# A layer's weight moved from behind a product's sums into the product's operand

## The diff under test

W0 is multiplied into the operand of the first product. While row 0 runs, each of the 16 blocks of the operand is transposed on TensorE (T), copied to SBUF by ScalarE, multiplied by W0 on TensorE (M), copied back by ScalarE, and then used (U); the tuple MIXING fixes that order by hand. The sums of the first product are then the increment of x itself, channels by nodes, and `project` is gone. A second copy of x, laid out channels by nodes by the host, is loaded in four pieces between the blocks; VectorE adds the sums to it (`join`). For rows 0, 14 and 15 TensorE transposes the result for the norm (`lift`); for the other rows a VectorE transpose of squares and 16 small ScalarE copies (`laid`) do that, now ahead of the norm. `lay` is gone. The identity matrix moves from the constants to the first load, and the folding of the later weights to another place.

```diff
+WEIGHTS_LOAD, WEIGHTS_ROW, FOLD_LOAD = 150, 8, 185
+QUICK = (0, 14, 15)
+TURNED_X = {10: (0, 1), 25: (1, 4), 75: (4, 8), 150: (8, 16)}
+MIXING = (("T15", "T14", "M15", "T13", "M14", "T12", "M13", "M12", "U15", "U14", "U13",
+           "T11", "T10", "M11", "T9", "M10", "T8", "M9", "M8", "U12", "U11", "U10", "U9", "U8", "T7")
+          + tuple(x for k in range(7, 0, -1) for x in (f"T{k - 1}", f"M{k}", f"U{k}")) + ("M0", "U0"))
...
+            def y1_turned(i):
+                k = NB - 1 - i
+                act.wait_ge(m_turn, i + 1)
+                nc.scalar.copy(yt1(k), ps_t[i % 2]).then_inc(m_turned, 1)
+
+            def y1_mixed(i):
+                k = NB - 1 - i
+                act.wait_ge(m_mix, i + 1)
+                nc.scalar.copy(y13[:, k, :, :].rearrange("p k c -> p (k c)"), ps_m[i % 2]).then_inc(m_mixed, 1)
...
+            def join(row):
...
+                dve.wait_ge(e1_agg, row + 1)
+                step(row, 1, nc.vector.tensor_tensor(x1[:, row, :], x1[:, row, :], agg[:, :], ALU.add))
+                if row in QUICK:
+                    dve.sem_inc(e1_lift, 1)
+                    return
+                nc.vector.transpose(sq[:, :, :].rearrange("p k c -> p (k c)"), x1[:, row, :]).then_inc(e1_joined, 1)
...
             def norm(row):
...
-                step(1, nc.vector.tensor_tensor(x_row, x_row, ps_x, ALU.add))
...
-            def lay(row):
-                dve.wait_ge(y2_ready, row + 1)
-                nc.vector.transpose(sq[:, :, :].rearrange("p k c -> p (k c)"),
-                                    x1[:, row, :, :].rearrange("p k c -> p (k c)")).then_inc(x_lay, 1)
...
-            def project(row):
-                pe.wait_ge(e1_agg, row + 1)
-                if row == 0:
+            def y1_turn(i):
...
                     pe.wait_ge(x_in[0], 16)
-                for i in range(KT // 2):
+                if i >= 2:
+                    pe.wait_ge(m_turned, i - 1)
+                for c in range(KT // 2):
+                    two = y13[:, k, 2 * c:2 * c + 2, :].rearrange("p k f -> p (k f)")
+                    last = nc.tensor.transpose(ps_t[i % 2][:, c * P:(c + 1) * P], two, ident)
+                last.then_inc(m_turn, 1)
+
+            def lift(row):
+                pe.wait_ge(e1_lift, QUICK.index(row) + 1)
+                for c in range(KT // 2):
+                    last = nc.tensor.transpose(ps_x[:, 2 * c:2 * c + 2, :].rearrange("p k c -> p (k c)"),
+                                               x1[:, row, c * P:(c + 1) * P], ident)
+                last.then_inc(e1_out, 1)
+
+            def y1_mix(i):
+                k = NB - 1 - i
+                pe.wait_ge(m_turned, i + 1)
+                if i >= 2:
+                    pe.wait_ge(m_mixed, i - 1)
+                for c in range(KT // 2):
                     for side in SIDES:
-                        last = nc.tensor.matmul(ps_x[side, i * P:(i + 1) * P], agg[:, i * P:(i + 1) * P][:, side], w0,
+                        last = nc.tensor.matmul(ps_m[i % 2][side, c * P:(c + 1) * P], yt1(k)[:, c * P:(c + 1) * P][:, side], w0,
                                                 start=True, stop=True)
-                last.then_inc(e1_out, 1)
+                last.then_inc(m_mix, 1)
```

More of the change, by code:

```diff
@@ L23 @@
 BACKS = 4
-WEIGHTS_LOAD, WEIGHTS_ROW = 150, 8
+WEIGHTS_LOAD, WEIGHTS_ROW, FOLD_LOAD = 150, 8, 185
[4 more added lines that the diff above has]
+          + tuple(x for k in range(7, 0, -1) for x in (f"T{k - 1}", f"M{k}", f"U{k}")) + ("M0", "U0"))
 FIRST = ((15, 16), (12, 15), (8, 12), (0, 8))
-US = {"double": 3.46, "single": 1.74, "block": 2.49, "landing": 2.2, "project": 0.6, "turn": 0.6, "gates": 1.55,
-      "back": 0.45, "flush": 0.75, "norm": 3.6, "root": 0.5, "h": 0.8, "turned": 2.6, "lay": 0.6, "laid": 3.8, "unturn": 0.6, "spread": 3.8, "rest": 30.0, "reset": 0.5, "argument": 0.95,
+US = {"double": 3.46, "single": 1.74, "block": 2.49, "landing": 2.2, "join": 1.0, "lift": 0.5, "turn": 0.6, "gates": 1.55,
+      "back": 0.45, "flush": 0.75, "norm": 3.1, "root": 0.5, "h": 0.8, "turned": 2.6, "laid": 4.1, "unturn": 0.6, "spread": 3.8, "reset": 0.5, "argument": 0.95,
       "update": 0.95, "keep": 0.95, "tanh": 0.5, "state": 0.95, "y3": 0.5, "halves": 1.0, "hop": 0.2, "begin": 9.0, "inputs": 8.0}
@@ L80, in ended, with h, root, norm @@
         if product == 1:
-            self.step(at, "project", row)
+            def h(at):
+                self.later(at, "dve", "h", row, US["h"], lambda at: self.known[2].update({row: at}))
+            def root(at):
+                self.later(at, "act", "root", row, US["root"], h)
+            def norm(at):
+                self.later(at, "dve", "norm", row, US["norm"], root)
+            def join(at):
+                if row in QUICK:
+                    self.after_lift = norm
+                    self.step(at, "lift", row)
+                else:
+                    self.later(at, "act", "laid", row, US["laid"], norm)
+            self.later(at, "dve", "join", row, US["join"] - 0.5 * (row in QUICK), join)
         else:
@@ L99, in do_step @@
         after = self.free["pe"] + US["hop"]
[L100 to L109, removed]
+        if stage == "lift":
+            self.after_lift(after)
         elif stage == "back":
@@ L249, in run, with build @@
             self.free["pe"] = min((x for x in waits if now < x < NEVER), default=now)
-def build(nc, blocks, x, consts_in_, staged_in, out):
+def build(nc, blocks, x, turned_x, consts_in_, staged_in, out):
     f32 = mybir.dt.float32
@@ L280, in build @@
         part = sb("part", [P, NB, B])
-        x1w = sb("x1w", [P, NB * KT * C + 2 * C])
-        x1 = x1w[:, :NB * KT * C].rearrange("p (b k c) -> p b k c", b=NB, k=KT)
+        x1 = sb("x1", [P, NB, KT * C])
         y13 = sb("y13", [P, NB, KT, C])
[L286 to L293, removed]
+        front = sb("front", [P, NB * KT * C + 2 * C + P])
+        y2 = front[:, :NB * KT * C].rearrange("p (b k c) -> p b k c", b=NB, k=KT)
+        w0 = front[:, NB * KT * C:NB * KT * C + 2 * C]
+        ident = front[:, NB * KT * C + 2 * C:]
+        consts = sb("consts", [P, 2 * G])
+        wc = [consts[:, i * G:(i + 1) * G] for i in range(2)]
         bias = sb("bias", [P, 2, 5])
@@ L305, in build @@
         r = sb("r", [P, B // 2])
+        xn = r[:, :].rearrange("p (k c) -> p k c", c=C)
         z = [sb(f"z{i}", [P, B // 2]) for i in range(2)]
@@ L319, in build @@
         ps_y3 = ps[:, 3, B // 2:]
-        ps_x = ps[:, 3, :B // 2]
+        ps_x = ps[:, 3, :B // 2].rearrange("p (k c) -> p k c", c=C)
+        ps_t = [ps[:, i, :B // 2] for i in range(2)]
+        ps_m = [ps[:, i, :B // 2] for i in range(2, 4)]
         ps_f = ps[:, 0, :]
@@ L337, in x_rows @@
             lo, hi = FIRST[batch]
-            return x1[:, lo:hi, :, :].rearrange("p a k c -> p (a k) c")
+            return y2[:, lo:hi, :, :].rearrange("p a k c -> p (a k) c")
         def y1_rows(batch):
@@ L351, in spread, with yt1 @@
             return stat(batch, i).unsqueeze(2).to_broadcast([P, (hi - lo) * KT, C])
+        def yt1(k):
+            return part[:, 10 + k % 4, :B // 2]
         staged = mt_all[:, :, :].rearrange("p a b -> p (a b)")[:, :8 * C + 12]
@@ L362, in build @@
         flushed = sem("flushed")
+        xt_in = [sem(f"xt_in{i}") for i in range(len(TURNED_X))]
+        m_turn = sem("m_turn")
+        m_turned = sem("m_turned")
+        m_mix = sem("m_mix")
+        m_mixed = sem("m_mixed")
         x_in = [sem(f"x_in{b}") for b in range(len(FIRST))]
@@ L377, in build @@
         e1_agg = sem("e1_agg")
+        e1_joined = sem("e1_joined")
+        e1_lift = sem("e1_lift")
         e1_out = sem("e1_out")
@@ L383, in build @@
         y2_ready = sem("y2_ready")
-        x_lay = sem("x_lay")
         x_laid = sem("x_laid")
@@ L408, in _ @@
             for b, (lo, hi) in enumerate(FIRST):
-                end = hi * KT * C if b else NB * KT * C + 2 * C
-                sp.dma_start(x1w[:, lo * KT * C:end], x[:, lo * KT * C:end]).then_inc(x_in[b], 16)
+                end = hi * KT * C if b else NB * KT * C + 2 * C + P
+                sp.dma_start(front[:, lo * KT * C:end], x[:, lo * KT * C:end]).then_inc(x_in[b], 16)
             for i, load in enumerate(LOADS):
+                if i in TURNED_X:
+                    lo, hi = TURNED_X[i]
+                    sp.dma_start(x1[:, lo:hi, :].rearrange("p b n -> p (b n)"), turned_x[:, lo * KT * C:hi * KT * C])\
+                        .then_inc(xt_in[list(TURNED_X).index(i)], 16)
                 if i == WEIGHTS_LOAD:
@@ L423, in _ @@
                     sp.wait_ge(g_state, GATES.index((product, row)) + 1)
-                    sp.dma_start(out[row, :, :], x1[:, row, :, :]).then_inc(stored, 16)
+                    sp.dma_start(out[row, :, :], x1[:, row, :]).then_inc(stored, 16)
             sp.wait_ge(stored, 16 * NB)
@@ L438, in y1_root @@
                 nc.scalar.activation(stat(b, 3), stat(b, 2), ACT.Sqrt).then_inc(y1_std, 1)
-            for b in range(len(FIRST)):
```

(123 more changed lines are left out.)

## The program it belongs to

```python
# x: 8192 x 64, adj: 8192 x 8192, all float32
h = maximum(layernorm(x), 0)
x = x + (adj @ h) @ W0                        # first product
h = maximum(layernorm(x), 0)
def ggc(x, adj, W, wih, whh, bih, bhh):       # a gated unit
    m = adj @ (x @ W)
    gi = m @ wih.T + bih;  gh = x @ whh.T + bhh
    r = sigmoid(i_r + h_r);  z = sigmoid(i_z + h_z);  n = tanh(i_n + r * h_n)
    return (1 - z) * n + z * x
g = relu(ggc(h, adj, ...1))                   # second product
x = x + relu(ggc(g, adj, ...2))               # third product
```

## Baseline

| | before |
|---|---|
| median of 3 runs | 1415.44 us |
| profiled execution, its time | 1414.99 us |
| its span | 1413.2 us |
| TensorE busy | 1385.4 us (98%) |
| VectorE busy | 547.5 us (39%) |
| ScalarE busy | 229.1 us (16%) |
| blocks loaded, 1 MB each | 526 |
| moved by DMA | 557.45 MB, mean 394 GB/s |
| chain that ended last | PE 95%, DMA 4% |

### One profiled run, no edit

How to read it: one execution, slowest core, us unless ns; L and a number is a source line. 1 busy time by engine, 2 the same in 40 slices (tenths; PEclk the granted TensorE clock), 3 DMA queues, 4 the chain that set the end, 5 groups by cost and what they waited for, 6 DMA issues and landing times.

```text
span 1413.2 us, 16886 instructions
## 1 busy us (share of the span) xinstructions
PE 1385.4 (98%) x6796; PEld 470.7 (33%) x6796; DVE 547.5 (39%) x986; ACT 229.1 (16%) x767; POOL 0.2 (0%) x4
## 2 busy tenths in 40 slices
PE   5899999999999999999999999999999999999998
PEld 1233333333333333333333333333333333333332
DVE  6222214221313322334578763431522506011888
ACT  1100101010101101112153342211201101020233
POOL 0000000000000000000000000000000000000000
PEclk9999999999999999999999999999999999999999
DMA  9999999999999999999899999999999999988994
GB/s 388 422 420 421 422 420 421 420 422 422 420 409 384 414 386 358 381 384 359 313 379 420 421 420 422 420 421 422 421 422 421 389 419 368 420 299 311 415 421 162
DMA packets 78989, 557.45 MB, mean 394 GB/s; under 512 B 8768, under 2 KB 10944, under 8 KB 11456
## 3 DMA queue, kind: packets, MB, share of 16 engines
q1 hardware_dynamic: 78912, 556.38, 97.0%
HBM read 554.24 MB, written 2.10 MB: 394 GB/s over the span
## 4 chain that ended last, share of the span: by engine, by line
PE 95%; DMA 4%; DVE 0%; SPq 0%; issue 0%; DVEq 0%
PE acc L792 54%; PE acc L797 38%; DMA raw<-in_blocks 4%; PE ps L832 1%; PE ps L826 1%; PE ps L828 1%; PE ps L807 0%; SPq L419 0%; DVE zh L703 0%; SPq L410 0%; PE ps L840 0%; DVE n L686 0%; DVE h_new L714 0%; DVE n L709 0%; DVE part L605 0%
## 5 line engine op out<-in xcount | busy, mean ns | idle before, releaser
L792 PE MATMUL acc<-raw,y 128*64 128x512 f32 x3536 | 767.2, 592 | 0.0
L797 PE MATMUL acc<-raw,y 128*64 128x512 f32 x2608 | 579.7, 596 | 20.8 <-DMA raw<-in_blocks 20.7
L792 PEld LDWEIGHTS acc<-raw,y 128*64 128x64 f32 x3536 | 253.5, 137 | 498.6 <-issue 498.3
L797 PEld LDWEIGHTS acc<-raw,y 128*64 128x64 f32 x2608 | 183.5, 137 | 389.1 <-issue 354.5
L596 DVE TENSOR_TENSOR part<-acc,part 64x512 f32<-64x512 f32 x192 | 131.6, 685 | 228.7 <-PE acc L797 207.3
L614 DVE TENSOR_TENSOR part<-acc,part 128x512 f32<-128x512 f32 x93 | 64.2, 692 | 174.3 <-PE acc L792 174.1
L605 DVE TENSOR_TENSOR part<-acc,part 64x512 f32<-64x512 f32 x184 | 127.3, 692 | 6.4
L597 DVE COPY part<-acc 64x512 f32<-64x512 f32 x19 | 13.0, 684 | 301.0 <-PE acc L792 296.7
L446 ACT ACTIVATE st<-st 128x4 f32<-128x4 f32 x16 | 3.3, 205 | 590.3 <-DVE st L652 590.3
L473 ACT ACTIVATE r<-ps,bias 128x256 f32<-128x256 f32 x32 | 15.1, 473 | 396.1 <-PE ps L828 396.1
L466 ACT COPY x1w<-sq 32x64 f32<-32x64 f32 x256 | 62.0, 242 | 39.0 <-DVE sq L664 36.2
(11 more groups left out here) (63 smaller groups left out, 276.9 us busy)
## 6 DMA issues: line engine op xcount, KB each, us to landing
raw<-in_blocks SPq DMA_DIRECT2D x526, 1024.0 KB, 14.5
out_x<-x1w SPq DMA_DIRECT2D x16, 128.0 KB, 6.1
x1w<-in_x SPq DMA_DIRECT2D x1, 1024.0 KB, 7.5
x1w<-in_x SPq DMA_DIRECT2D x1, 512.0 KB, 5.5
x1w<-in_x SPq DMA_DIRECT2D x1, 384.0 KB, 3.3
mt<-in_staged SPq DMA_DIRECT2D x1, 262.0 KB, 10.2
consts<-in_consts SPq DMA_DIRECT2D x1, 256.0 KB, 12.6
x1w<-in_x SPq DMA_DIRECT2D x1, 192.0 KB, 2.4
```

Source lines behind the costliest of these rows:

```text
L792: last = nc.tensor.matmul(bank[side, :], (y13, y2)[half][:, u["k"], kt, :], moving, start=opens and kt == 0, stop=closes and kt == KT - 1)
L797: last = nc.tensor.matmul(bank[side, :], (y13, y2)[half][:, u["k"], kt, :], moving, start=opens and kt < 2, stop=closes and kt >= KT - 2)
```

## Forecast, written ahead of the run

TensorE was taken to bound the kernel where the change saves. Head +6.2 and projections -5.7 gave +0.5 us; with a little taken off the 1415.44, the forecast was 1415.0 us, no change, range 1411.5 to 1419.0.

## On the chip

About level: a run takes 0.29% more time than it did.

The kernel became a little slower: 1419.45 us, the median of 7 runs (1418.87 to 1420.73), against 1415.63 us beside it (7 runs, 1415.3 to 1416.05). The ratio is 1.0029, with a 95% interval of 1.0019 to 1.0038: 3.8 us more, where 1415.0 (1411.5 to 1419.0) had been forecast. The profiled execution took 1419.08 us, against 1414.99 for that of the kernel before, and its span is 1417.3 us against 1413.2.

What follows compares the result with a forecast made beforehand.

Steps and rivals of the forecast that it cites:

- the wait in it: In each of row 0's last eight blocks, TensorE waits about 0.7 us for the copy of the mix.
- the turn: In the head, transposing each block of row 0 on TensorE, put at 0.4 us after the projection.
- the longer path to a row's second-layer operand: ScalarE's copies now lie in this path; it should hide behind other uses, with no cost in the sum.
- Matmuls taken out of the middle come off the end: Between 60 and 1400 us TensorE is always busy, so each removed projection saves its 0.44 us gap.
- Rows 14 and 15: These rows exchange their projection for two transposes, a change of about nothing.
- The net saving: Rows 1 to 13 each lose a projection gap of 0.44 us, 5.7 us together.
- The head costs 6.2 us: At the start, turns, mixes and copies for row 0 make layer two begin at about 69.5, 6.2 us later.
- The first use: In the head, the first use of a row 0 block was put at 17 us.
- the three uses: In the head, three uses of row 0 blocks following the start at 17 us, lasting to 22 us.
- the four mixes: In the head, four mixes after the first three uses, lasting to 26 us.
- the next five uses: In the head, five uses after the four mixes, lasting to 34.7 us.
- A little was taken off the sum: The head estimate was thought pessimistic, so the +0.5 us sum was lowered to reach 1415.0 us.

## Looking back

### Why the prediction was wrong

The forecast was 1415.0 us, no change, within 1411.5 to 1419.0; it came to 1419.45, with the kernel before at 1415.63.

The main cause: making the mixed operand delays the start of the second layer by 7.7 us of equal work, more than the 6.6 us that the 15 projections give back, and the larger part of the delay is waiting. For each of the last eight blocks of row 0 a turn, the mix, ScalarE's copy of the mix and the use stand in one unbroken line, 3.37 us a block, and TensorE stands still for the copy. With the mix moved one block ahead and the same work on TensorE, the second layer began 4.7 us earlier and the kernel took 1414.2 us, 5.1 less relative to the kernel before. With no turn or mix at all it took 1413.67. Of the 7.7 us, then, 4.7 were the waits (some 5.5 by the eight blocks' own periods; that run's first use came 0.9 us later), 1.7 the time of the turns, the mixes and row 0's lift that found no room between the blocks, and 1.3 what stays without turns and mixes.

Most of that delay had been forecast, and the wait in it rightly. What carried the time out of the range were two steps: the turn was priced too low in the head, and the longer path to a row's second-layer operand was put at nothing. Point by point:

- *Matmuls taken out of the middle come off the end, 0.44 us a row.* Right. With every projection issued twice in the kernel before, the time rose by 6.6 us, 15 x 0.44. Rows 14 and 15, said to exchange it for about nothing, pay 0.52 us for their lift: the two transposes take 0.37, and the piece behind them takes 0.15 us longer. The net saving is 15 x 0.44 - 2 x 0.52 = 5.6 us against 5.7 forecast.
- *The head costs 6.2 us; each of the last eight blocks runs a turn (0.4), a mix (0.4), a wait for the mix's copy (0.7) and a use (1.72), some 3.25 us.* The mechanism was right, the size low: 7.7. The first use (17.1 us against 17), the three uses, the four mixes and the next five uses (34.9 against 34.7) came as said. The last eight blocks took 3.37 us each where turn stood beside mix, and row 0 ended at 61.7 us and not at 60.5. The term that was too small is the turn. With the mix one block ahead a period took 2.67 us with a turn and 2.15 without: the turn costs 0.52, the mix 0.43. The wait is what the kernel after takes more without a turn, 2.85 - 2.15 = 0.70 us, as put. I had priced turn and mix alike after the projection, which costs 0.44; but the turn's two transposes take 0.37 and make what stands behind them 0.15 us longer, as a lift does. The lift of row 0 and the stream that fills again after the last wait bring the rest of the 1.5 us.
- Of the wait, ScalarE's copy is 0.38 us, and the copy begins 0.65 us after the mix's first record (59.52 and 58.87), 0.21 later than the 0.44 that a mix takes in a stream. The Trainium skill ("TensorE: Matmul & The Clock Gate", section "Single matmul latency") gives a single bf16 matmul a fixed part of about 166 ns beside the time of its columns. The lengths of the fp32 records here fit that, 273 ns at 128 columns and 592 at 512, which leaves 273 - 128 x (592 - 273) / 384 = 167 ns; but the profile models the ends of matmuls, so these lengths are no test of it, and the 0.21 us, in which the hand-over to ScalarE lies too, only leaves room for it.
- *A little was taken off the sum because the estimate of the head leaned pessimistic.* That was the wrong direction; it leaned the other way, by 1.5 us.
- *The longer path to a row's second-layer operand, in which ScalarE's copies now lie, hides behind other uses.* This step failed. TensorE never stood waiting for such an operand, but the order of work, fixed at build time, went round it: two uses that had served two products at once served one (219 double uses instead of 221), and their blocks were loaded a second time (528 loads instead of 526). Between 720 and 1240 us the DMA engines are busy throughout, at 416 GB/s (414 before), and TensorE waited for a block twice, which cost 1.75 us in all. With row 13 alone put on the short path through TensorE as well, the loads were 526, both waits were gone, and the kernel took 1417.96 us, 1.4 less relative to the kernel before.

The miss of 4.45 us is these terms together: 1.5 for the head, 1.75 for the waits for blocks, 0.1 for the lifts, 0.9 for what had been taken off the sum, and 0.2 because the kernel before measured 1415.63 and not 1415.44. They are read from single executions, and the medians carry some tenths of a microsecond of scatter beside them.

### What to carry to other kernels

Work moved into a stretch where an engine waits is free only if it fits into the wait and its results are ready when they are needed. Here TensorE had 2.49 - 1.72 = 0.77 us to spare for a block, and turn and mix took 0.95. A chain from TensorE through a copy back to TensorE should run at least one item ahead of its use; here each of eight blocks otherwise paid 0.7 us. Price a small operation by what the stream around it loses, not by its own length: the two transposes took 0.37 us and cost 0.52. Where an order of work is planned from latencies, a longer latency that causes no wait can still cost loads; count the loads of both versions.

### What the runs showed of the hardware that was not expected

The first small matmuls run at little more than half the later pace, although the granted clock reads 1.00, the level of 2.4 GHz, in that stretch (12 to 20 us). TensorE had been idle until 12.24 us but for two records at 6.61. In the chain of the kernel after, the eight records of a mix behind a turn take 1.05 us at 12.93 us and 0.59 at 24.28:

```profile
12.93 1.05 PE ps L895 x8
...
24.28 0.59 PE ps L895 x8
```

Where this slow part ends differs between executions. With row 13 lifted too, the 16 records of two mixes took 1.98 us at 16.15 instead of 1.19 at 16.09, and the double uses began at 73.94 us instead of 72.70 with the same head; the run mixed one block ahead lost its 0.9 us before the first use in the same way. In the kernel before the first uses ran slow as well (a pair of weight loads every 0.85 us up to 15.6 us, every 0.43 from 16.4), but waits for blocks behind them swallowed it. So a difference of about 1 us between single executions of such heads need not come from the edit. It does not explain why the change's runs spread over 1.9 us and those of the kernel before over 0.75: the kernel without turns and mixes, whose head waits for blocks again, spread over 1.9 us too. What makes that spread was not tried, and the profile does not show what holds the pace down.
